# Two LoRA layers merged and multiplied by Strassen's scheme: other slots for transposes, evictions, quarters and sums, and more places for the rows of B

## The edit

- The four transposed parts of a step in the first product stand before matmuls 0, 3, 6 and 9 of its 12, where they stood before 0, 1, 2 and 3 (in step 0 still so; two parts: before 0 and 6, where it was 0 and 2).
- In passes 0 and 1, the products M3 and M4 evict a bank in the slot after it is finished; the table of `up` is followed only from pass 2 on.
- The quarters have tables of their own for load, sum and store, and, in M3, two more places (`q_acc`) for the second and the third.
- 2 A1 is added to A1 W0 once, in the second product (doubled on GpSimd, summed on VectorE where ScalarE copied); before, it was loaded and added for each batch in the main passes.
- B has four places to load to, loaded up to two slots earlier; on ScalarE and VectorE its split stands ahead of the sums and splits of x in the slot.
- The sums for the bias (`scale_c`) stand ahead of those of A and of the quarters.

```diff
-B_LOAD_AT = {M3: (-2, -1, 3, 4, 7, 8, 11, 12), M7: (-2, -1, 2, 3, 6, 7, 10, 11)}
+B_LOAD_AT = {M3: (-4, -3, -2, -1, 3, 4, 7, 8), M7: (-4, -3, -2, -1, 2, 3, 6, 7)}
...
-        return 1 + (UP_AFTER[q % NPROD][m] if q % NPROD in (M4, M3) else finished(q, m))
+        ups = q % NPROD in (M4, M3) and q // NPROD >= PRE
+        return 1 + (UP_AFTER[q % NPROD][m] if ups else finished(q, m))
...
+    TURN_G_AT, AG_AT, AG_STORE_AT = (2, 3, 4, 8), (6, 7, 8, 10), 11
...
-        a1_row = over("a1_row", [P, KT, RANK], fp32, "q_half")
+        q_acc = over("q_acc", [P, 2, T // 2], fp32, "h_split")
+        a1_twice = over("a1_twice", [P, KT, BATCH, RANK], fp32, "x_in", 32 * K1)
+        b_more = over("b_more", [P, 2, P], fp32, "q_half")
...
-        P_ADD_AT = (4, 9, 14, 19)
...
+        P_LOAD_AT = {M3: (2, 3, 4, 10), M4: (2, 8, 15, 22)}
+        P_ADD_AT = {M3: (4, 7, 10, 14), M4: (5, 11, 18, 25)}
+        P_STORE_AT = {i: tuple(at + 1 for at in ats) for i, ats in P_ADD_AT.items()}
...
+        def q_place(u, e):
+
+            return e if u % 2 == 0 and e in (1, 2) else 0
...
-                if u == PRE * 2:
-
-                    sp.wait_ge(p_stored, PRE * 2 * 4 * 16)
-                sp.dma_start(a1_row[:, :, :], lora_a1[bass.ds(adapter_of(1, b), 1), :, :]
-                             .rearrange("o p (k r) -> (o p) k r", r=RANK)).then_inc(a1_row_loaded, 16)
...
-                if bu >= 2:
-                    sp.wait_ge(b_lo_ready, bu - 1)
-                sp.dma_start(b_raw[:, bu % 2, :],
+                if bu >= B_PLACES:
+                    sp.wait_ge(b_lo_ready, bu - B_PLACES + 1)
+                sp.dma_start(b_home(bu),
...
             for th in (1, 0):
+                for n in range(GROUPS) if th == 0 else ():
+
+                    pool.wait_ge(gp_done, NPART)
+                    part = slice(4 * n, 4 * n + 4)
+                    nc.gpsimd.tensor_tensor(a1_twice[:, part, :, :], f(a1_hi[:, part, :, :]), f(a1_lo[:, part, :, :]),
+                                            ALU.add).then_inc(a1_summed, 1)
+                    pool.wait_ge(a1_summed, 2 * n + 1)
+                    nc.gpsimd.tensor_tensor(a1_twice[:, part, :, :], a1_twice[:, part, :, :], a1_twice[:, part, :, :],
+                                            ALU.add).then_inc(a1_summed, 1)
...
-                    dve.wait_ge(a1_row_loaded, (w // 2 + 1) * 16)
-                    a1w0 = a_raw[:, 1, :, :].rearrange("p k r -> p (k r)")
-                    nc.vector.scalar_tensor_tensor(a1w0, a1_row[:, :, :].rearrange("p k r -> p (k r)"), 2.0, a1w0,
-                                                   ALU.mult, ALU.add).then_inc(a1_row_added, 1)
-                    dve.wait_ge(a1_row_added, w // 2 + 1)
...
+                if q == M3 and j in AG_AT:
+                    n = AG_AT.index(j)
+                    dve.wait_ge(g_turned, n + 1)
+                    dve.wait_ge(a1_summed, 2 * n + 2)
...
+                    nc.vector.tensor_tensor(
+                        ag[:, :, 4 * n:4 * n + 4, :], a1_twice[:, 4 * n:4 * n + 4, :, :].rearrange("p i b r -> p b i r"),
+                        x_sum[n % XS][:, :].rearrange("p (i b r) -> p b i r", i=4, b=BATCH),
+                        ALU.add).then_inc(ag_added, 1)
...
+                for b in b_units_at(g, B_SPLIT_AT):
+                    b_split_lo(*b)
                 for qq, k in x_tiles_at(g, X_LO_AT, X_SPLIT_FIRST):
                     if k >= 2:
                         x_split_lo(qq, k)
...
-                for b in b_units_at(g, B_SPLIT_AT):
-                    b_split_lo(*b)
+                if (n := scale_at(g)) is not None:
+                    scale_c(n)
                 if (v := a_unit_at(g)) is not None:
                     a_add(v)
                     a_split_lo(v)
...
+                    turn_at = {0: (), 2: (0, 6), 4: (0, 3, 6, 9) if s > 0 else (0, 1, 2, 3)}[len(turns)]
+
+                    def turn_before(n):
+                        if n in turn_at:
+                            turn_part(*turns[turn_at.index(n)])
+
                     for k, place, kk in tiles:
-                        if turns and kk in ((0, 2) if len(turns) == 2 else range(4)):
-                            turn_part(*turns.pop(0))
+                        turn_before(kk)
```

More of the change, by code:

```diff
@@ L75, in two_layer_lora_kernel @@
     BANKS = 4
+    B_PLACES = 4
     assert KT == MT and MH == 8 and KH == 8 and BATCH * RANK == P and R2 == 32 and TT == 4
@@ L339, in two_layer_lora_kernel @@
         ag_added = sem("ag_added")
-        a1_row_loaded = sem("a1_row_loaded")
-        a1_row_added = sem("a1_row_added")
+        a1_summed = sem("a1_summed")
         b1_stored = sem("b1_stored")
@@ L381, in two_layer_lora_kernel @@
         a_lo_ready = sem("a_lo_ready")
-        b_loaded = [sem(f"b_loaded{i}") for i in range(2)]
+        b_loaded = [sem(f"b_loaded{i}") for i in range(B_PLACES)]
         b_hi_ready = sem("b_hi_ready")
@@ L387, in two_layer_lora_kernel @@
         h_lo_ready = sem("h_lo_ready")
-        q_loaded = sem("q_loaded")
+        q_loaded = [sem(f"q_loaded{i}") for i in range(3)]
         p_added = sem("p_added")
-        p_stored = sem("p_stored")
+        p_stored = [sem(f"p_stored{i}") for i in range(3)]
         c_zeroed = sem("c_zeroed")
@@ L424, in x_tile, with b_home @@
             return x_of(q // NPROD, block_no(dh, th), k)
+        def b_home(bu):
+            n = bu % B_PLACES
+            return b_raw[:, n, :] if n < 2 else b_more[:, n - 2, :]
         def stores(b, pl):
@@ L503, in a_unit_at, with quarters_at, q_uses, q_home @@
             return None
-        P_ADD_AT = (4, 9, 14, 19)
-        def p_add_at(g, late):
-            for e, at in enumerate(P_ADD_AT):
-                q, j = divmod(g - late - at, STEPS)
-                pl, i = divmod(q, NPROD)
-                if j == 0 and 0 <= pl < PRE and i in (M3, M4):
-                    return pl * 2 + 1 - DOWN[i][0], e
-            return None
+        P_LOAD_AT = {M3: (2, 3, 4, 10), M4: (2, 8, 15, 22)}
+        P_ADD_AT = {M3: (4, 7, 10, 14), M4: (5, 11, 18, 25)}
+        P_STORE_AT = {i: tuple(at + 1 for at in ats) for i, ats in P_ADD_AT.items()}
+        def quarters_at(g, table):
+            out = []
+            for q in (g // STEPS - 1, g // STEPS):
+                pl, i = divmod(q, NPROD)
+                if 0 <= pl < PRE and i in table:
+                    out += [(pl * 2 + 1 - DOWN[i][0], e) for e, at in enumerate(table[i]) if q * STEPS + at == g]
+            return out
+        def q_place(u, e):
+            return e if u % 2 == 0 and e in (1, 2) else 0
+        def q_uses(place, u, e):
+            return sum(q_place(uu, ee) == place for uu in range(u + 1) for ee in range(4) if (uu, ee) < (u, e))
+        def q_home(u, e):
+            at = q_place(u, e)
+            return q_acc[:, at - 1, :] if at else q_half[:, :]
+        def wait_all_stored(eng, units):
+            for place in range(3):
+                eng.wait_ge(p_stored[place], q_uses(place, units, 0) * 16)
         C_ADD = [((1, 1), M5, tuple(range(8, 16))), ((0, 1), M3, tuple(range(0, 16, 2))),
@@ L628, in load_b @@
                     sp.wait_ge(down_done, PRE * 4)
-                    sp.wait_ge(p_stored, PRE * 2 * 4 * 16)
+                    wait_all_stored(sp, PRE * 2)
                     sp.wait_ge(small_stored, 3 * 16)
                     sp.wait_ge(b1_stored, BATCH * 16)
-                if bu >= 2:
-                    sp.wait_ge(b_lo_ready, bu - 1)
-                sp.dma_start(b_raw[:, bu % 2, :],
+                if bu >= B_PLACES:
+                    sp.wait_ge(b_lo_ready, bu - B_PLACES + 1)
+                sp.dma_start(b_home(bu),
                              pb_t[rows, 2 * (pl - PRE) + th:2 * (pl - PRE) + th + 1, :, m * P:(m + 1) * P]
-                             .broadcast_to([QUADS, R2, P])).then_inc(b_loaded[bu % 2], 16)
+                             .broadcast_to([QUADS, R2, P])).then_inc(b_loaded[bu % B_PLACES], 16)
             def load_q(u, e):
@@ L647, in load_q @@
                     sp.wait_ge(small_stored, 3 * 16)
-                else:
-                    sp.wait_ge(p_stored, n * 16)
+                if n == 2 * 4:
+                    wait_all_stored(sp, 2)
+                place = q_place(u, e)
+                if q_uses(place, u, e) > 0:
+                    sp.wait_ge(p_stored[place], q_uses(place, u, e) * 16)
+                if place > 0 and pl == 0:
+                    sp.wait_ge(g_turned, 1)
+                if place > 0 and pl > 0:
+                    sp.wait_ge(c_turned, pl * 2)
                 src = (qd_t if pl == 0 else pd_t)[:, col:col + T // 2]
@@ L653, in load_q @@
                     src = q_t[:, col:col + T // 2]
-                sp.dma_start(q_half[:, :], src).then_inc(q_loaded, 16)
+                sp.dma_start(q_home(u, e), src).then_inc(q_loaded[place], 16)
             def store_p(u, e):
@@ L664, in store_p @@
                     dst = pb_t[2 if diff else pl, :, 0:RANK, col:col + T // 2]
```

(53 more changed lines are left out.)

## The program it belongs to

```python
def reference(x, ids0, ids1, W0, bias0, A0, B0, W1, b1, A1, B1):
    # layer 0, residual
    x = x + (einsum('bsd,od->bso', x, W0) + bias0
             + einsum('bsr,bor->bso', einsum('bsd,brd->bsr', x, A0[ids0]), B0[ids0]))
    # layer 1, residual, SCALING = 2
    x = x + (einsum('bti,oi->bto', x, W1) + b1
             + 2 * einsum('btr,bro->bto', einsum('bti,bir->btr', x, A1[ids1]), B1[ids1]))
    return x
```

## Baseline

| what | value |
|---|---|
| time, median of 3 | 2106.14 us (2105.08 to 2106.29) |
| time of the profiled execution | 2106.67 us |
| its span | 2104.9 us |
| TensorE busy | 2063.8 us (98%), granted clock 1.0 |
| VectorE busy | 1597.7 us (76%) |
| ScalarE busy | 729.7 us (35%) |
| GpSimd busy | 713.2 us (34%) |
| TensorE idle, 0 to 25 us | 14.8 us |
| TensorE idle, 25 to 200 us (first product and the head of the second) | 8.8 us |
| TensorE idle, 200 to 350 us | 5.2 us |
| TensorE idle, 350 to 1000 us | 5.5 us |
| TensorE idle, 1000 to 2000 us | 3.7 us |
| TensorE idle, 2000 us to the end | 3.3 us |
| DMA, mean | 218 GB/s; 25 to 50 us: 337 GB/s |

### Profiler output for the unedited kernel

How to read it: one execution, slowest core, us unless ns; L and a number is a source line. 1 busy time by engine, 2 the same in 40 slices (tenths; PEclk the granted TensorE clock), 3 DMA queues, 4 the chain that set the end, 5 groups by cost and what they waited for, 6 DMA issues and landing times.

```text
span 2104.9 us, 27960 instructions
## 1 busy us (share of the span) xinstructions
PE 2063.8 (98%) x9388; PEld 1708.6 (81%) x9388; DVE 1597.7 (76%) x2181; ACT 729.7 (35%) x1295; POOL 713.2 (34%) x505
## 2 busy tenths in 40 slices
PE   6999999999999999999999999999999999999999
PEld 5887787878787888888888888888888887888887
DVE  5587778977778888677877687877776886777885
ACT  5563223323322333333333333333333333333332
POOL 2133405451214453122544031554040544221353
PEclk9999999999999999999999999999999999999999
DMA  9886747895747796646797555798564689564776
GB/s 304 267 291 204 228 134 230 263 330 156 227 120 219 237 313 194 200 145 188 222 310 239 177 177 148 218 296 282 146 220 128 208 264 323 148 217 118 218 222 193
DMA packets 285050, 459.08 MB, mean 218 GB/s; under 512 B 27628, under 2 KB 90092, under 8 KB 284396
## 3 DMA queue, kind: packets, MB, share of 16 engines
q1 hardware_dynamic: 216940, 334.59, 51.5%
q10 hardware_dynamic: 67968, 122.71, 19.1%
HBM read 383.80 MB, written 74.45 MB: 218 GB/s over the span
## 4 chain that ended last, share of the span: by engine, by line
PE 81%; DVE 8%; DMA 5%; issue 3%; SPq 2%; ACT 1%; POOL 0%; ACTq 0%; DVEq 0%; POOLq 0%
PE acc L1512 24%; PE acc L1508 24%; PE acc L1503 24%; PE h_acc L1437 2%; PE h_acc L1433 2%; DVE w_lo L1044 2%; DMA b_raw<-pb_t 2%; PE acc L1447 1%; DVE x_sum L1059 1%; DVE xop_lo L1070 1%; DVE c_out L1223 1%; DVE c_acc L1153 1%; PE h_acc L1436 1%; DVE b_split L1108 1%; DVE c_pre L1223 1%
## 5 line engine op out<-in xcount | busy, mean ns | idle before, releaser
L845 POOL TENSOR_TENSOR w_raw<-w_raw,w_second 128x512 f32<-128x512 f32 x464 | 660.2, 1424 | 1241.5 <-DMA w_second<-wc_t 655.7
L1044 DVE TENSOR_TENSOR w_lo<-w_raw,w_hi 128x512 fp32r<-128x512 f32 x672 | 575.9, 860 | 378.7 <-ACT w_hi L882 376.2
L882 ACT ACTIVATE w_hi<-w_raw 128x512 fp32r<-128x512 f32 x672 | 424.0, 631 | 1204.8 <-PE acc L1512 1015.5
L1503 PE MATMUL acc<-xop_hi,w_hi 128*128 128x512 f32 x2688 | 734.6, 393 | 7.7 <-DVE c_pre L1223 6.8
L1512 PE MATMUL acc<-xop_hi,w_lo 128*128 128x512 f32 x2688 | 719.2, 390 | 0.1
L1508 PE MATMUL acc<-xop_lo,w_hi 128*128 128x512 f32 x2688 | 719.2, 390 | 0.0
L1503 PEld LDWEIGHTS acc<-xop_hi,w_hi 128*128 128x128 f32 x2688 | 504.0, 188 | 112.8 <-ACT w_hi L882 8.8
L1512 PEld LDWEIGHTS acc<-xop_hi,w_lo 128*128 128x128 f32 x2688 | 504.7, 188 | 105.6 <-DVE w_lo L1044 1.0
L1508 PEld LDWEIGHTS acc<-xop_lo,w_hi 128*128 128x128 f32 x2688 | 505.1, 188 | 104.6
L1070 DVE TENSOR_TENSOR xop_lo<-x_sum,xop_hi 128x512 fp32r<-128x512 f32 x240 | 158.4, 681 | 1.8 <-ACT xop_hi L895 1.7
L1223 DVE TENSOR_TENSOR c_out<-acc,c_out 128x512 f32<-128x512 f32 x224 | 150.1, 681 | 5.3 <-PE acc L1447 3.8
(11 more groups left out here) (99 smaller groups left out, 1003.5 us busy)
## 6 DMA issues: line engine op xcount, KB each, us to landing
w_raw<-wc_t SPq DMA_DIRECT2D x448, 256.0 KB, 3.8
w_second<-wc_t ACTq DMA_DIRECT2D x320, 256.0 KB, 4.4
w_raw<-v_t SPq DMA_DIRECT2D x208, 256.0 KB, 4.1
w_second<-v_t ACTq DMA_DIRECT2D x144, 256.0 KB, 4.8
x_in<-x_t SPq DMA_DIRECT2D x128, 256.0 KB, 5.8
out_t<-c_out SPq DMA_DIRECT2D x128, 256.0 KB, 5.2
w_part<-w_t SPq DMA_DIRECT2D x32, 512.0 KB, 7.7
x_pre<-w_t SPq DMA_DIRECT2D x64, 256.0 KB, 5.9
```

The source lines that it names most:

```text
L845: nc.gpsimd.tensor_tensor(w_raw[:, r, :], w_raw[:, r, :], w_second[:, n % RAW2, :], ALU.add if sign > 0 else ALU.subtract).then_inc(w_summ ...
L882: nc.scalar.activation(flat(w_hi[:, s % RING, :, :]), w_raw[:, r, :], ACT.Copy).then_inc(w_hi_ready, 1)
L1044: nc.vector.tensor_tensor(flat(w_lo[:, s % RING, :, :]), w_raw[:, s % RAW, :], f(flat(w_hi[:, s % RING, :, :])), ALU.subtract).then_inc(w_ ...
L1503: nc.tensor.matmul(bank[:, :], w_hi[:, s % RING, kk, :], xop_hi[:, place, :], start=(k == 0), stop=False)
```

## On the chip

Faster: a run takes 0.81% less time than it did.

| | time, median | of before, 95% interval |
|---|---|---|
| before | 2105.61 us (2102.86 to 2111.76, 6 runs) | |
| changed | 2087.80 us (2084.76 to 2090.45, 6 runs) | 0.9919 [0.9906, 0.9932] |

The kernel became 17.8 us faster (14 to 20 us by the interval). Between the two profiled executions the span fell by 19.6 us, from 2104.9 to 2085.3 us.

A forecast was written before the change was run, and what follows sets the result against it. TensorE was taken as the bound, busy 2063.8 of 2104.9 us, leaving 41 us idle. Gains of 13.5 us less perhaps 1.5 us of new waits left 12 us: 2094 us, range 2087 to 2102.

The forecast's parts named there:

- All that can be won is idle time of TensorE.: Whole kernel: no matmul is taken away, so at most TensorE's 41 us of idle time can be won.
- The split of B falls by about 3 of 4.7 us.: TensorE's 4.7 us wait for B's split falls by about 3: four places, split before sums, A1 off VectorE in main passes.
- The transposes give 5 us.: W0's transposes wait 6.5 us in 12 pieces for ScalarE's copies; three matmuls between parts end most: 5 us.
- The 1.2 us that three matmuls were said to take: Spacing between two transposed parts of W0: three matmuls, about 1.2 us, where there was one.
- Evictions and quarters give 5 us.: First passes: 6.8 us of eviction waits; three places for quarters, wider load-to-sum gaps and evictions one slot earlier return 5 us.
- The waits for the bias sums and vp_lo give 0.5 us.: TensorE's waits for the bias sums (2.0 us) and vp_lo (1.6) are moved little; 0.5 us counted.
- 1.5 us of new waits: Cost of four A1 sums moved to VectorE and eight small GpSimd operations in the second product: perhaps 1.5 us.
- The rival, transposes that hold back the loads of the next parts.: Later transposes delay copies, stores of V and next loads where DMA is nearly full: 2111 us; slower given 0.04.
- the term of B: Forecast gain from the split of B: about 3 of its 4.7 us of TensorE waits.

## Afterwards

### Why the prediction was right on the way, only just on the range, and low on the gain

**The main cause.** TensorE was held up by operands that other engines delivered late, and the change delivers them earlier. The largest part is the split of the rows of B in the main passes (2 to 5), 9.0 of the 19.6 us between the profiled executions: before, matmuls started 8.5 us late there in all, always one that takes a tile of B or the one behind it; in the changed kernel none does. Four things were changed for it: four places instead of two and earlier loads, the split ahead of the sums of x, and A1 out of these passes. With places and loads put back these passes lost 5.4 us, with A1 put back as well 8.2, with the order alone 3.4: the remedies overlap. ScalarE's waits for loads of B fell from 52.3 us to none, but they are not the whole cause: with the order alone put back they stayed at none, and 3.4 us were lost. Next come the evictions and quarters in the first two passes (5.6 us in their stage) and the spacing of the transposes (4.6 us in the first product).

**"All that can be won is idle time of TensorE."** The gain stayed below the 41 us of this bound, but as a way to price a wait the step was wrong. Idle time fell by 11.7 us, and busy time by 7.9 us, with the same 9388 matmuls. A matmul's record is 0.39 us long while the next starts 0.227 us after it, so up to 0.16 us of each stop count as busy, and so does the 0.11 us by which the matmul behind a late one comes later. The Trainium skill ("Perfetto Trace Analysis", Identifying the Most-Contended Engine) says that matmul busy time is a poor measure of the distance to the limit, as matmuls are pipelined. This trace agrees: in passes 2 to 5 idle time fell by 4.8 us and the time by 9.0.

**"The split of B falls by about 3 of 4.7 us."** This is the term that failed: the passes in which it lies gave 9.0 us. The 4.7 us counted the idle time at one line; the late matmul starts sum to 8.5. And all of it went, where only part had been granted. The early loads, the order and the absence of A1 help one another, above all in the last block product of a pass (M6), where the DMA engines are 95% busy and all 8 loads of B were late with two places. In M6 the order pays only with the loads in time: with late loads and A1 in place, the order alone won 4.4 us in three other products and lost 3.1 in M6.

**"The transposes give 5 us."** Right. The first product fell from 141.1 to 136.6 us, and with the old spacing put back it took 141.6 us, with the 6.5 us of waits for the copies back in 12 pieces. The 1.2 us that three matmuls were said to take add up records that overlap: by the starts it is 0.78 us (61.15 to 61.93), and 1.13 us from one transposed part to the next, where it was 0.67. ScalarE's copy takes 0.60, so it was enough.

```profile
60.80 0.60 PE L1413 MATMUL acc<-ident,w_part 128*128 128x128 f32 x4
61.15 0.94 PE L1549 MATMUL acc<-xop_hi,w_hi 128*128 128x512 f32 x3
61.93 0.60 PE L1413 MATMUL x_sum<-ident,w_part 128*128 128x128 f32 x4
```

**"Evictions and quarters give 5 us."** Right in size: 5.6 us in the rest of passes 0 and 1, although the longer wait for vp_lo (below) lies there too. The mechanism is shown for each, in a product of its own. The quarters: VectorE's waits for them, 21.9 us before, fell to 0.5, and the third block product (M2) of pass 0 from 52.5 to 49.0 us; with one place and the old slots put back, the waits (12.0 and 11.3 us) came back and that product took 55.9. The evictions: the second block product (M3) of pass 1 fell from 50.8 to 49.0 us, and took 50.8 again with the old slot alone put back. The whole stage lost 6.9 and 5.7 us in these two runs, but about 2.4 us of each were matmuls at the lower granted clock (0.50) behind stops of up to 4.07 and 3.15 us, so these are not the sizes of the two remedies.

**"The waits for the bias sums and vp_lo give 0.5 us."** The 2.0 us of waits for the bias sums are gone, but the two products in which they stood (M6 of passes 0 and 1) fell by only 0.7 us together, as other waits stand there now; no run put the order of these sums back. The wait for vp_lo, the low part of a transposed piece of W0, went the other way, from 1.6 to 3.3, and back to 1.6 with the old spacing of the transposes.

**"1.5 us of new waits", from the sums of A1.** Low by the profile, and with another cause: the wait for vp_lo rose by 1.7 us, that for the split of layer 0's B by 0.8, and that for the load of its rows by 2.2. With the old spacing of the transposes vp_lo was back at 1.6 and the other two were absent, so the spacing makes at least the first two; the load's wait varied from run to run with the spacing kept (0 to 2.7 us). The four sums of A1 on VectorE brought no wait with their name, and no run put them back alone.

**The rival, transposes that hold back the loads of the next parts.** It did not come: the wait for W0's parts was 14.8 us before and 14.0 after.

**The sum.** Forecast was 12 us. Measured were 17.8 us, and the term of B, 9.0 us for 3, is as large as the difference. The range held by 0.8 us (2087.8 against 2087), with runs on either side of its bound (2084.8 to 2090.5), so that it held is partly luck.

### What to carry to other kernels

Where matmuls are issued back to back, price a stall by the distance between the starts of successive matmuls against the regular one, not by the idle time at the line: the records overlap, and a stage can win more than the idle time that it shows. A load that is late mostly where another stream fills the DMA engines wants its lead set for that stage, with more places. Its consumer may stand ahead of work that can wait, but only once the load is in time. Remedies for one wait overlap, so what each is worth must be measured with the others in place. And where a remedy put back costs more than it gave, look at the granted clock behind the stop before another cause is sought.

### What the runs showed of the hardware

At a granted clock of 1.0 (2.4 GHz) a stream of 128x512 matmuls starts one every 0.227 us, with a weight load before each. At 0.50 (1.2 GHz), behind the stop of 4.07 us in the run with the quarters put back, it starts one every 0.427 us. Behind a matmul that started late for its tile of B the next one started 0.34 us later in all 14 cases of passes 2 to 5 of the kernel before, 0.11 us more than in the stream.
